# Routed rows scattered in pairs, VectorE's routing a step behind TensorE, and the first tile's W1 loaded ahead of its rows

**Profile.** One profiled execution on the slowest core, in us unless ns is written; L12 is line 12 of the kernel. 1 busy time (PEld: TensorE's weight loads), 2 busy tenths in 40 slices (PEclk: granted clock), 3 DMA queues, 4 the chain that ended last, 5 costly groups with the idle time before them and its releaser, 6 DMA issues.

```text
span 506.2 us, 10200 instructions
## 1 busy us (share of the span) xinstructions
PE 444.5 (88%) x3586; PEld 375.1 (74%) x3586; DVE 364.4 (72%) x803; ACT 326.8 (65%) x523; POOL 174.8 (35%) x220
## 2 busy tenths in 40 slices
PE   5697989999989786848897997999999999999992
PEld 4354666767766454537797997999898897988982
DVE  4457676777677984465888985677778787788872
ACT  1133677567556554736887784788779769688870
POOL 5144340452526663030453432123331213313323
PEclk9898999999999997978998999899999999999998
DMA  7675524334213125740567699677886977978932
GB/s 234 181 217 174 195 89 157 115 111 136 91 63 135 69 103 183 275 149 2 198 189 208 212 279 277 214 230 229 255 238 223 317 247 207 306 226 270 285 43 34
DMA packets 44624, 93.19 MB, mean 184 GB/s; under 512 B 6990, under 2 KB 30350, under 8 KB 38684
## 3 DMA queue, kind: packets, MB, share of 16 engines
q1 hardware_dynamic: 35340, 81.56, 48.6%
q0 software_dynamic: 7152, 9.46, 9.4%
q10 hardware_dynamic: 2080, 1.49, 1.0%
HBM read 63.10 MB, written 14.32 MB: 153 GB/s over the span
## 4 chain that ended last, share of the span: by engine, by line
PE 55%; DVE 14%; issue 11%; ACT 6%; DMA 5%; POOL 5%; SPq 3%; ACTq 0%; DVEq 0%; POOLq 0%
PE bank L1381 14%; PE S L1345 12%; DVE nmax L941 5%; PE bank L1448 4%; PE S L1480 4%; PE S L1358 4%; PE bank L1431 3%; PE bank L1440 2%; PE bank L1515 2%; DMA lists<-zero 2%; ACT hf L1157 2%; DMA w_in<-in_W 2%; PE bank L1423 2%; ACT Q L1119 2%; POOL x2n L608 1%
## 5 line engine op out<-in xcount | busy, mean ns | idle before, releaser
L577 POOL DMA_INDIRECT out<-y,slot x39 | 70.0, 1795 | 171.1 <-DVE y L849 92.3
L941 DVE TENSOR_REDUCE nmax<-S 128x4 f32<-128x1024 f32 x64 | 78.2, 1222 | 42.3 <-PE S L1480 40.7
L1345 PE MATMUL S<-xgT,Q 128*128 128x256 f32 x512 | 99.9, 294 | 5.3 <-DVE xgT L817 5.3
L1345 PEld LDWEIGHTS S<-xgT,Q 128*128 128x128 f32 x512 | 82.3, 197 | 5.8 <-issue 5.7
L1253 ACT ACTIVATE prob<-S 128x1024 f32<-128x1024 f32 x64 | 65.7, 1026 | 31.7 <-PE S L1503 30.1
L1157 ACT ACTIVATE hf<-S,b1c 128x256 f32<-128x256 f32 x128 | 53.2, 467 | 41.9 <-PE S L1345 41.7
L1345 PE MATMUL S<-xgT,K 128*128 128x256 f32 x256 | 74.2, 290 | 0.0
L794 DVE TENSOR_TENSOR K<-w_in,Q 128x1024 fp32r<-128x1024 f32 x46 | 56.1, 1224 | 22.1 <-ACT Q L1119 22.0
L1381 PE MATMUL bank<-W2p,hp 128*128 128x256 f32 x528 | 68.9, 287 | 0.0
L1381 PEld LDWEIGHTS bank<-W2p,hp 128*128 128x128 f32 x528 | 65.7, 194 | 0.0
L833 DVE TENSOR_TENSOR hp<-hf,hp 128x512 fp32r<-128x512 f32 x64 | 44.2, 691 | 26.3 <-ACT hp L1177 26.3
(11 more groups left out here) (205 smaller groups left out, 814.5 us busy)
## 6 DMA issues: line engine op xcount, KB each, us to landing
w_in<-in_W SPq DMA_DIRECT2D x46, 1024.0 KB, 7.1
K<-flat_k SPq DMA_DIRECT2D x24, 256.0 KB, 2.4
Q<-flat_q SPq DMA_DIRECT2D x24, 256.0 KB
xg<-lists SPq DMA_DIRECT2D x16, 265.0 KB, 5.0
b_in<-in_b SPq DMA_DIRECT2D x23, 128.0 KB, 6.2
lists<-zero SPq DMA_DIRECT2D x9, 265.0 KB, 8.8
cin<-in_ctxT SPq DMA_DIRECT2D x8, 256.0 KB, 3.5
xin<-in_x SPq DMA_DIRECT2D x8, 256.0 KB, 3.9
```

Of the source, the lines that this page charges most:

```text
L577: st_y[i % 4].after(pool.indirect_dma_start(out=out, out_offset=bass.IndirectOffsetOnAxis(ap=slot[i % 4][:, t:t + 1], axis=0), in_=y[i % 2 ...
L941: max_done.after(dve.tensor_reduce(nmax[n % 4][:, :, :, m].rearrange("p t r -> p r t"), S1[:].rearrange("p r (t k) -> p r t k", t=TT), AX. ...
L1345: ins = pe.matmul(h_bank[pair][:, u, 0:n], W1p[k][a][:, kc, m * P:(m + 1) * P], xgT[k][c][:, kc, 0:n], start=(j == 0), stop=(j == len(term ...
```

**Old kernel.**

| | before |
|---|---|
| median of 3 runs | 505.88 us (505.12 to 507.62) |
| the profiled execution's own time | 507.57 us |
| its span | 506.2 us |
| PE busy | 444.5 us (88%) |
| DVE busy | 364.4 us (72%) |
| ACT busy | 326.8 us (65%) |
| POOL busy | 174.8 us (35%) |
| PE busy, granted clock, 140 to 160 us | 17.08 us, 1.00 |
| PE busy, granted clock, 160 to 180 us | 17.34 us, 1.00 |
| PE busy, granted clock, 196 to 216 us | 17.17 us, 0.86 |
| PE busy, granted clock, 216 to 240 us | 14.57 us, 0.79 |
| PE busy, granted clock, 316 to 398 us | 82.00 us, 0.97 |

**Task.**

```python
x = x + xattn(layernorm(x), ctx, ctx, Wq, Wk, Wv, Wo, bo, masks)     # 8 x 256 x 256, 16 heads
flat = layernorm(x).reshape(-1, 256)
gate = softmax(flat @ w_gate.T)                                       # 2048 x 8
topk_scores, topk_idx = top_k(gate, 2)
cw = (one_hot(topk_idx, 8) * topk_scores[..., None]).sum(axis=1)
h = gelu(einsum('td,edh->teh', flat, W1) + b1)                        # 8 experts, 256 -> 1024
y = einsum('teh,ehd->ted', h, W2) + b2                                # 1024 -> 256
x = x + einsum('ted,te->td', y, cw)
```

**Patch.** Group 0's routing on DVE is spread over steps 45 to 48 and its scatter is moved from step 50 to 49; groups 1 and 2 get DVE's part a step later than PE's, and their scatters go from 57 to 58 and from 62 to 66. Within a scatter, each pair of indirect DMAs (the two copies of 128 rows) waits until the last pair has landed. SP issues the first tile's W1 before it waits for the scatters and loads the rows, from step 65 on. DVE's low parts of the first tile's W1 and rows come ahead of routing and list work in their steps, and ACT's high parts of that W1 come a step earlier.

```diff
     ROUTES = {
-        0: dict(logits=45, choose=46, gate_exp=47, gates=48, tags=48, count=48, places=49, rows=49, scatter=50),
-        1: dict(logits=53, choose=53, gate_exp=54, gates=55, tags=55, count=55, places=56, rows=56, scatter=57),
-        2: dict(logits=59, choose=59, gate_exp=60, gates=61, tags=61, count=60, places=61, rows=61, scatter=62),
-        3: dict(logits=69, choose=69, gate_exp=70, gates=71, tags=71, count=71, places=72, rows=72, scatter=73),
+        0: dict(logits=44, choose=45, gate_exp=46, count=46, gates=47, tags=47, places=47, rows=48, scatter=49),
+        1: dict(logits=53, choose=54, gate_exp=55, count=55, gates=56, tags=56, places=56, rows=57, scatter=58),
+        2: dict(logits=59, choose=60, gate_exp=61, count=61, gates=62, tags=62, places=62, rows=63, scatter=66),
+        3: dict(logits=69, choose=70, gate_exp=70, count=71, gates=71, tags=71, places=72, rows=72, scatter=73),
...
-    LISTED = {0: (2, 62), 1: (3, 73), 2: (4, 81), 3: (5, 87)}
+    LISTED = {0: (2, 63), 1: (3, 73), 2: (4, 81), 3: (5, 87)}
...
         due[step]["total"] = stage
+        due[step + 1 if stage == 0 else step]["lists"] = stage
...
-        SP_TILES = {66: (0, 1), 74: (2,), 77: (3,), 80: (4,), 84: (5,), 88: (6,)}
+        SP_TILES = {65: (0, 1), 74: (2,), 77: (3,), 80: (4,), 84: (5,), 88: (6,)}
...
+            w1, w2 = (w[bass.ds(e, 1)].rearrange("o p a b -> (o p) a b") for w in (W1, W2))
             if i == 0:
+                sp.wait_ge(pe_misc.sem, filled_by("q", NB - 1))
+                ld_w1[0].after(sp.dma_start(w1_in[0], w1))
                 for n in range(NB - len(SURE)):
                     sp.wait_ge(st_list[n % KEPT].sem, 16 * TT * TOP * (n // KEPT + 1))
...
-            else:
-                sp.wait_ge(pe_misc.sem, filled_by("q", NB - 1))
-            ld_w1[k].after(sp.dma_start(w1_in[k], w1))
+            if i:
+                ld_w1[k].after(sp.dma_start(w1_in[k], w1))
...
             def scatter(i):
-                ns = GROUPS[i]
                 pool.wait_ge(rows_done.sem, 2 * (i + 1))
                 pool.wait_ge(x2n_tag.sem, 2 * (i + 1))
-                for u, n in enumerate(ns):
+                landed = None
+                for u, n in enumerate(GROUPS[i]):
                     for t in range(TT):
+                        if landed:
+                            pool.wait_ge(*landed)
                         for k in range(TOP):
-                            st_list[n % KEPT].after(pool.indirect_dma_start(
+                            now = st_list[n % KEPT].after(pool.indirect_dma_start(
                                 out=lists, out_offset=bass.IndirectOffsetOnAxis(
                                     ap=rows[i % 2][:, k, u * TT + t:u * TT + t + 1], axis=0),
                                 in_=x2n[:, n % KEPT, t], in_offset=None))
+                        landed = (st_list[n % KEPT].sem, now)
...
@@ DVE, in each step, ahead of routing @@
+                if s in (UNIT_STEP - 3, UNIT_STEP - 2):
+                    w1_low(0, s - UNIT_STEP + 3)
+                if s == UNIT_STEP - 1:
+                    rows_low(0)
                 if "places" in now:
                     places(now["places"])
...
-                if "total" in now:
+                if "lists" in now:
                     assert next(working, "done") == "done"
-                    working = lists_of(now["total"])
+                    working = lists_of(now["lists"])
                 if s < UNIT_STEP:
                     for _ in range(LIST_OPS // 2):
                         next(working, None)
-                if s in (UNIT_STEP - 3, UNIT_STEP - 2):
-                    w1_low(0, s - UNIT_STEP + 3)
-                if s == UNIT_STEP - 1:
-                    rows_low(0)
...
@@ ACT @@
-                if s in (UNIT_STEP - 3, UNIT_STEP - 2):
-                    w1_high(0, s - UNIT_STEP + 3)
+                if s in (UNIT_STEP - 4, UNIT_STEP - 3):
+                    w1_high(0, s - UNIT_STEP + 4)
```

More of the change, by code:

```diff
@@ L125, in build @@
     ROUTES = {
-        0: dict(logits=45, choose=46, gate_exp=47, gates=48, tags=48, count=48, places=49, rows=49, scatter=50),
-        1: dict(logits=53, choose=53, gate_exp=54, gates=55, tags=55, count=55, places=56, rows=56, scatter=57),
-        2: dict(logits=59, choose=59, gate_exp=60, gates=61, tags=61, count=60, places=61, rows=61, scatter=62),
-        3: dict(logits=69, choose=69, gate_exp=70, gates=71, tags=71, count=71, places=72, rows=72, scatter=73),
-        4: dict(logits=77, choose=77, gate_exp=78, gates=79, tags=79, count=79, places=80, rows=80, scatter=81),
-        5: dict(logits=83, choose=83, gate_exp=84, gates=85, tags=85, count=85, places=86, rows=86, scatter=87)}
-    LISTED = {0: (2, 62), 1: (3, 73), 2: (4, 81), 3: (5, 87)}
+        0: dict(logits=44, choose=45, gate_exp=46, count=46, gates=47, tags=47, places=47, rows=48, scatter=49),
+        1: dict(logits=53, choose=54, gate_exp=55, count=55, gates=56, tags=56, places=56, rows=57, scatter=58),
+        2: dict(logits=59, choose=60, gate_exp=61, count=61, gates=62, tags=62, places=62, rows=63, scatter=66),
+        3: dict(logits=69, choose=70, gate_exp=70, count=71, gates=71, tags=71, places=72, rows=72, scatter=73),
+        4: dict(logits=77, choose=77, gate_exp=78, count=79, gates=79, tags=79, places=80, rows=80, scatter=81),
+        5: dict(logits=83, choose=83, gate_exp=84, count=85, gates=85, tags=85, places=86, rows=86, scatter=87)}
+    LISTED = {0: (2, 63), 1: (3, 73), 2: (4, 81), 3: (5, 87)}
     START, LAST = -16, 100
@@ L414, in sp_tile @@
                                         .rearrange("(t p) e -> p t e", p=P)))
-            w1, w2 = (w[bass.ds(e, 1)].rearrange("o p a b -> (o p) a b") for w in (W1, W2))
             if i >= 2:
```

**Forecast.** PE, DVE and ACT feed one another in program order, so any one's wait is paid by all. Terms: 505.9 + 12.5 + 2 - 3 - 2.5 = 515 us; predicted 514 us, 505 to 521 in 8 of 10 cases.

**After the run.** Run time went up by 3.0%.

The changed kernel took 522.8 us (median of 10 runs, 518.58 to 526.93) and the kernel before 506.94 us (median of 10 runs). The ratio is 1.0299, with a 95% interval of 1.0257 to 1.0341. The profiled execution of the changed kernel took 524.88 us, its span is 523.7 us against 506.2 us.

The account below looks back on a forecast made before the run.

Parts of the forecast that it names:

- main cause: Steps 49 to 51: the first group's scatter ahead of batch 3's LayerNorm on GpSimd makes PE idle some 12.5 us more.
- what it counted as returned: DVE's wait for the logits, 3 us over groups 0 and 1, and PE's wait at the first tile, 2.5 us.
- The prediction's term for the wait: Eight scatters ahead of batch 3's LayerNorm: three waits of 4.1 us and a last pair of 2.2 us, 14.5 us.
- The slow clock: After PE's added idle time at batch 3's transposes: a dip of the clock, costing an estimated 2 us.
- The step that failed: Routing in groups 0 and 1: DVE's wait for the logits goes, returning about 1.5 us each, 3 us in the sum.
- The first tile: Before the first tile, where PE waited 5.26 us for DVE: DVE's new order gives some 2.5 us back.
- the later load of the first rows: Ahead of the first tile: group 2's later scatter delays this load about 7 us, within slack of over 10 us.

**Why the prediction was right in its main cause and wrong in what it counted as returned.**

**The main cause, as predicted.** The time rose by 3% because the change puts the first group's scatter one step earlier on GpSimd, ahead of batch 3's second LayerNorm, whose rows TensorE transposes in the step after. TensorE's products waited there 14.76 us and its weight loads 14.99 us, where the weight loads had waited 0.15 us and the products not at all. With that scatter a step later again, and all else as changed, the kernel took 506.95 us (0.9983 of the kernel before); with that scatter a step earlier as the only change of the kernel before, it took 519.88 us (1.0269). The Trainium skill's page "PSUM — Partial Sum Buffer" (Engine vs sequencer instructions) says of ScalarE, VectorE and GpSimd that their queues are strict FIFO; the trace agrees: the inputs of batch 3's LayerNorm were computed on DVE by 157.1 us, and GpSimd began it at 171.28.

**The length of the scatter was nearly right, its start was not.** The prediction's term for the wait said: a pair with its landing takes 4.1 us, three such waits and a last pair 14.5 us, from 151.7 us on. Measured were 15.4 us, from 155.9 us on. Taking the waits for landing out of the changed kernel shortened the eight scatters to 10.1 us and TensorE's wait to 9.45 us, so 5.3 of the 14.76 us belong to the pacing (each pair of scatters waiting until the last pair has landed). The page "DMA: Bandwidth & Descriptors" of the Trainium skill (Anatomy of one DMA) gives about 2.0 us of fixed cost, most of it the receipt of the write; the landings here, 2.5 us in the median before and 2.8 after, are somewhat longer. The start missed because batch 2's LayerNorm, which runs ahead of the scatter, itself came 4.2 us later (153.27 against 149.04), as the steps ahead of it did: the maximum of step 48 was at 149.11 against 144.89, 0.6 us of which was there at step 44 already; the rest came with the new routing steps, as told below. TensorE, too, came later, its weight loads to 159.62 instead of 157.16, so its wait grew less than that: 14.8 us of extra idle time against the 12.5 us forecast, 2.3 us short. Between steps 51 and 52 the two traces part by 15.6 us, the 14.8 and 0.7 us at the slow clock.

**The slow clock was sized too low.** The prediction took 2 us. About 3.8 us were lost in three places. From batch 3's transposes to the next maximum the changed kernel took 1.9 us (174.61 to 176.50) and the kernel before 1.2 us (157.31 to 158.48), which is 0.7. From step 52 to step 57 the distance grew by 4.2 us, and in the kernel with the scatter a step later by 1.1 us, which leaves 3.1. Of these 0.8 came right behind the wait, where the granted clock was 0.77 (174 to 183 us), and 2.3 between the maxima of steps 55 and 56, which lie 5.5 us apart instead of 3.2. There the clock was 0.57 (188 to 196 us), behind TensorE's 2.8 us wait for the chosen experts. The kernel with the scatter a step later has that wait too, and a clock of 1.00 behind it (169 to 177 us); why it fell a second time in the one and not in the other is not shown.

**The step that failed: 3 us returned at the logits.** The prediction said that VectorE's wait for the logits, 2.70 us in group 1, comes back as time when the routing runs a step later, 1.5 us in each of two groups. The new routing steps by themselves made the kernel slower, not faster, with a ratio of 1.004 (1.0001 to 1.0079). In group 1 VectorE no longer waited for the logits, and TensorE waited less for VectorE's maxima, 0.9 instead of 3.8 us. But TensorE then waited 2.8 us for the chosen experts, since it counts them in step 55, one step behind the choice in 54, where it had been two; and VectorE's own waits for TensorE's scores rose from 11.7 to 18.7 us (120 to 222 us). In group 0 there was nothing to win: VectorE took up its logits in the kernel before, at 140.62, without a wait, and the change leaves the choice one step behind the logits, both a step earlier. These earlier logits went ahead of the product of K, before which TensorE then waited 2.0 us for VectorE. The prediction also left out the clock here: it was 0.51 from 137 to 144 us, against 1.00 before, and the product of K took 2.90 us instead of 1.69. It was low at this place in all four kernels with the new routing steps and in none of the three with the old ones; what made it fall is not isolated. Steps 44 to 51 took 1.9 us longer than before (0.6 us of distance became 2.5). Idle time of VectorE was read as time of the kernel, without asking what TensorE would wait for next.

**The first tile, as predicted.** The prediction gave 2.5 us back where TensorE waits for VectorE before the first tile's first product; the distance fell from 20.6 us at step 63 to 17.9 us at the first product, which is 2.7 us, and TensorE's wait for VectorE from 5.26 to 2.88 us. Also right was that the later load of the first rows would cost nothing: TensorE turned them without a wait for the load, but luck had a part: the slack shrank from 15.7 to 3.5 us, by 12.2 us where the prediction had about 7, and the shortest landing of such a load took 2.7 us. With the new routing steps alone and with the pacing alone TensorE's wait stayed at 5.3 us, so the gain lies in the rest of the change, VectorE's new order or W1 ahead of the rows; these two were not taken apart.

**The sum.** In the two profiled executions the distance grew by 1.9 us (steps 44 to 51), 15.6 (to step 52), 4.2 (to step 57), and fell by 1.7 (to step 63) and 2.7 (to the first product); that makes 17.3 us, and the spans differ by 17.5. The medians differ by 15.9 us. The prediction's terms, 12.5 + 2 - 3 - 2.5, make 9. Of the 8.3 us that are missing, 4.3 belong to the routing (1.9 + 1.1 - 1.7 = 1.3 us lost, its own stretch of slow clock included, where 3 were to be won), 2.3 to the wait behind the scatter (14.8 for 12.5) and 1.8 to the clock behind it (3.8 for 2); the first tile gave 0.2 us more than forecast, and the rest is rounding.

**What to carry to other kernels.**

A queue that is idle 65% of the time is no free place to put waits: look up what stands behind them in the same queue, and which engine waits for that. Here one step of order, as the only change, cost 2.7%, and the pacing, as the only change, at most 0.7%. Before counting an engine's wait as time that a reordering returns, find who waits for that engine next; a producer and a consumer that are set one step closer together trade one wait for another.

**What the runs showed of the hardware.**

After TensorE had waited 9.45 us (the changed kernel without the waits for landing), 10.78 us (the kernel before with its first scatter a step earlier) and 14.76 us (the changed kernel), its granted clock averaged 0.77, 0.66 and 0.77 over some 9 us (166 to 175, 166 to 175 and 174 to 183 us), and four transposes took 1.12 us instead of 0.66 us. One indirect scatter of 128 rows holds GpSimd for 1.26 us with its issue whether or not anything waits for it (eight in 10.1 us), and waiting for the landing of each pair made eight of them 15.4 us. In the first group the three waits were 1.74 to 2.42 us each.
